# Reordering GpSimd and ScalarE work in the first step of a graph kernel, one flag branch, and announced loops

## The diff under test

In the first step GpSimd interpolates the level of tile f before it adds the column half, no longer after. ScalarE makes two of the four level sums of the next tile after the first and third group of weight copies; the other two stay behind the copies. The two branches on the flag become one outer branch with the exact path nested in it. Every loop is opened by a helper that asks for an announcement of its back edge (`hint_back_edge=True`); the bounds and bodies of the loops are the same.

```diff
+        def loop(eng, first, end):
+            return nc.Fori(first, end, engines=bass.OrderedEngineSet([eng.engine]), hint_back_edge=True)
...
             def first_step(f, odd):
+                guess(0, f, odd)
                 add_columns(f, 1, 2 * f + 2)
-                guess(0, f, odd)
                 add_columns(f + 1, 0, 2 * f + 3)
...
                     def between(k):
                         if s == 0 and new and k in (1, 3):
                             split_hi(0, f + 1, k // 2)
+                        if s == 0 and new and k in (0, 2):
+                            sum_above(s, nxt, k // 2)
...
                     if s == 0 and new:
-                        for k in range(K):
+                        for k in range(2, K):
                             last = sum_above(s, nxt, k)
                         last.then_inc(sums_ready, 1)
...
-                with v.If(worst > 8191):
-                    exact_path(e, win, target[:, odd:odd + 1])
-                    if s == 1:
-                        keep_last_equals(e, win)
-                if s == 0:
-                    with v.If(worst > 0):
-                        keep_last_equals(e, win)
+                with v.If(worst > (0 if s == 0 else 8191)):
+                    if s == 0:
+                        with v.If(worst > 8191):
+                            exact_path(e, win, target[:, odd:odd + 1])
+                    else:
+                        exact_path(e, win, target[:, odd:odd + 1])
+                    keep_last_equals(e, win)
...
-                with v.Fori(2, HALF - 1) as j:
+                with loop(v, 2, HALF - 1) as j:
                     frame(2 * j, 0, taken=3)
                     frame(2 * j + 1, 1, taken=3)
...
```

More of the change, by code:

```diff
@@ L341, in _ @@
                 step0(i)
-            with sp.Fori(3, T - 1) as i:
+            with loop(sp, 3, T - 1) as i:
                 step0(i, i - 3)
@@ L406, in _ @@
             step1(3)
-            with sp.Fori(4, T) as f:
+            with loop(sp, 4, T) as f:
                 step1(f)
@@ L448, in _ @@
                 layer(1)
-                with sp.Fori(1, HALF - 1) as j:
+                with loop(sp, 1, HALF - 1) as j:
                     layer(2 * j, (0, j))
@@ L591, in _ @@
             add_columns(0, 0, 1)
-            with pool.Fori(0, HALF - 1) as j:
+            with loop(pool, 0, HALF - 1) as j:
                 first_step(2 * j, 0)
@@ L597, in _ @@
             add_columns(T - 1, 1, 2 * T)
-            with pool.Fori(0, HALF) as j:
+            with loop(pool, 0, HALF) as j:
                 second_step(2 * j, 0)
@@ L668, in take_xt @@
                     act.wait_ge(wq_split, 1)
-                with act.Fori(0, HALF) as j:
+                with loop(act, 0, HALF) as j:
                     for b in range(2):
@@ L756, in _ @@
                 frame(1, 1)
-                with act.Fori(1, HALF - 1) as j:
+                with loop(act, 1, HALF - 1) as j:
                     frame(2 * j, 0)
@@ L794, in _ @@
                 layer(3)
-                with act.Fori(2, HALF) as j:
+                with loop(act, 2, HALF) as j:
                     layer(2 * j, (0, j))
@@ L879, in apply @@
             def apply(dst, src):
-                with v.Fori(0, T) as t:
+                with loop(v, 0, T) as t:
                     ts(dst[:, t, :], src[:, t, :], mean[:, t, 0:1], rstd[:, bass.ds(t, 1)], ALU.subtract, ALU.mult)
@@ L905, in projections @@
                     v.wait_ge(pt_made, T)
-                with v.Fori(0, HALF) as j:
+                with loop(v, 0, HALF) as j:
                     for b in range(2):
@@ L970, in exact_path @@
                 v.drain()
-                with v.Fori(0, EXACT):
+                with loop(v, 0, EXACT):
                     v.tensor_tensor(mid, lf[:, 0:1], hf[:, 0:1], ALU.add)
@@ L1398, in _ @@
                 layer(1)
-                with v.Fori(1, HALF) as j:
+                with loop(v, 1, HALF) as j:
                     layer(2 * j, (0, j))
@@ L1442, in projections @@
                 middle = (HALF + 1) // 2
-                with pe.Fori(1, middle) as j:
+                with loop(pe, 1, middle) as j:
                     for b in range(2):
@@ L1447, in projections @@
                     pe.wait_ge(m0_in[1], 32)
-                with pe.Fori(middle, HALF) as j:
+                with loop(pe, middle, HALF) as j:
                     for b in range(2):
@@ L1634, in _ @@
                     frame(f, f % 2, ready=f)
-                with pe.Fori(2, HALF - 1) as j:
+                with loop(pe, 2, HALF - 1) as j:
                     frame(2 * j, 0)
@@ L1678, in _ @@
                 adjacency(pass_no, 3)
-                with pe.Fori(2, HALF) as j:
+                with loop(pe, 2, HALF) as j:
                     for odd in range(2):
```

## The computation

```python
def _adj_from_feats(Xa, W1, W2, W3):
    logits = (Xa @ W1) @ W2 @ (Xa @ W3).T / TAU
    idx = jnp.argsort(-logits, axis=1)
    vals = jnp.take_along_axis(logits, idx, axis=1)
    csum = jnp.cumsum(jax.nn.softmax(vals, axis=1), axis=1)
    k_i = jnp.sum(csum < P_NUC, axis=1) + 1          # P_NUC = 0.9
    ...                                              # keep the first k_i of each row
    return jax.nn.softmax(jnp.where(keep, logits, -jnp.inf), axis=1)
...
Rf = S / jnp.clip(S.sum(axis=1, keepdims=True), 1e-12)
Rb = S / jnp.clip(S.sum(axis=0), 1e-12)[:, None]
for s in range(STEPS):                               # STEPS = 2
    A = _adj_from_feats(Xa, W1, W2, W3)
    Xf, Xb, Xa = Rf @ Xf, Rb @ Xb, A @ Xa
    Z = Z + (Xf @ U1[s] + Xb @ U2[s] + Xa @ U3[s])
...                                                  # then three more products with the graph
```

## Baseline

| what | value |
| --- | --- |
| median of three runs | 3337.24 us |
| profiled execution | 3337.68 us |
| its span in the profile | 3335.6 us |
| mean granted TensorE clock | 0.925 of full speed |
| TensorE matmul busy | 2708.0 us (81%) |
| VectorE busy | 2375.8 us (71%) |
| ScalarE busy | 1879.7 us (56%) |
| GpSimd busy | 567.8 us (17%) |

### Its profile

How to read it: one execution, slowest core, us unless ns; L and a number is a source line. 1 busy time by engine, 2 the same in 40 slices (tenths; PEclk the granted TensorE clock), 3 DMA queues, 4 the chain that set the end, 5 groups by cost and what they waited for, 6 DMA issues and landing times.

```text
span 3335.6 us, 60625 instructions
## 1 busy us (share of the span) xinstructions
PE 2708.0 (81%) x19762; PEld 1972.0 (59%) x19762; DVE 2375.8 (71%) x5883; ACT 1879.7 (56%) x1852; POOL 567.8 (17%) x1211
## 2 busy tenths in 40 slices
PE   0757777777777627898898888999869999999899
PEld 0345555556556404555555555555558887888788
DVE  4477777677777568777778877777867776677555
ACT  1567677667767367777777777777232222333333
POOL 0132332233233012122222211222000000000000
PEclk9979899889899768999999999999989999999999
DMA  4123222322232201222222222222613333554565
GB/s 150 41 84 116 98 85 90 111 97 85 85 116 77 84 7 45 75 68 72 66 73 76 66 76 67 75 71 75 199 61 115 121 119 116 163 165 163 172 212 169
DMA packets 205208, 334.39 MB, mean 100 GB/s; under 512 B 93664, under 2 KB 151776, under 8 KB 205024
## 3 DMA queue, kind: packets, MB, share of 16 engines
q1 hardware_dynamic: 205024, 332.51, 30.7%
HBM read 240.84 MB, written 60.95 MB: 90 GB/s over the span
## 4 chain that ended last, share of the span: by engine, by line
issue 41%; PE 28%; POOLq 12%; DVE 9%; DVEq 4%; POOL 3%; ACT 1%; DMA 1%; SPq 1%; ACTq 0%
PE acc L1574 4%; PE acc L1575 4%; PE acc L1576 4%; PE acc_z L1574 3%; PE acc_z L1576 3%; PE acc_z L1575 3%; DVEq L1120 2%; POOLq L528 2%; POOL wide L507 2%; DVE cand L1034 2%; POOLq L517 1%; DVE pb L1028 1%; PE acc_p L1579 1%; PE acc_p L1580 1%; PE acc L1579 1%
## 5 line engine op out<-in xcount | busy, mean ns | idle before, releaser
L650 ACT ACTIVATE pt<-acc 128x512 f16<-128x512 f32 (+1 forms) x416 | 225.8, 543 | 331.7 <-PE acc L1503 204.0
L1574 PE MATMUL acc<-m0h,a_h 128*128 128x257 f16 (+1 forms) x1352 | 372.4, 275 | 34.6 <-issue 28.3
L1526 PE MATMUL acc_p<-m0h,pt 128*128 128x257 f16 x1352 | 378.8, 280 | 0.5 <-ACTq L662 0.5
L1574 PE MATMUL acc<-wide,a_h 128*128 128x512 f16 (+1 forms) x1014 | 369.6, 364 | 8.2 <-DVE wide L1370 8.2
L1528 PE MATMUL acc_p<-m0h,pt 128*128 128x257 f16 x1352 | 376.2, 278 | 0.0
L1527 PE MATMUL acc_p<-m0l,pt 128*128 128x256 f16 x1352 | 374.6, 277 | 0.0
L1576 PE MATMUL acc<-m0h,a_l 128*128 128x257 f16 (+1 forms) x1352 | 370.7, 274 | 0.0
L1575 PE MATMUL acc<-m0l,a_h 128*128 128x256 f16 x1352 | 369.7, 273 | 0.0
L1575 PE MATMUL acc<-wide,a_h 128*128 128x512 f16 (+1 forms) x1014 | 368.8, 364 | 0.0
L1576 PE MATMUL acc<-wide,a_l 128*128 128x512 f16 (+1 forms) x1014 | 366.3, 361 | 0.0
L696 ACT ACTIVATE dump<-e,minus_one 128x3327 f16<-128x3327 f32 x104 | 319.1, 3068 | 5.8 <-issue 1.9
(11 more groups left out here) (333 smaller groups left out, 6791.3 us busy)
## 6 DMA issues: line engine op xcount, KB each, us to landing
a<-adj_t SPq DMA_DIRECT2D x104, 832.0 KB, 4.5
pt<-adj_t SPq DMA_DIRECT2D x52, 832.0 KB, 4.5
da_h<-a_h SPq DMA_DIRECT2D x52, 416.0 KB, 2.6
da_l<-a_l SPq DMA_DIRECT2D x52, 416.0 KB, 3.4
a_h<-da_h SPq DMA_DIRECT2D x52, 416.0 KB, 3.3
a_l<-da_l SPq DMA_DIRECT2D x52, 416.0 KB, 3.9
a<-adj_n SPq DMA_DIRECT2D x26, 832.0 KB, 4.6
pt<-adj_n SPq DMA_DIRECT2D x26, 832.0 KB, 4.7
```

The lines of the kernel that those rows point to most:

```text
L650: act.activation(pt[:, half, 4 * g:4 * g + blocks(g), :].rearrange("p t c -> p (t c)"), wt[g % 2][:, 0:w], ACT.Copy, scale=SCALE_P).then_i ...
L1526: mm(acc_p[:, 0:D + 1], ph, m0h[:, kt, 0:D + 1], start=kt == 0, stop=False)
L1574: mm(acc[:, 0:width], wh, mh, start=(pass_no > 1 and kt == 0), stop=False)
```

## Measured

New time over old: 0.9822, so faster.

The changed kernel takes 3277.44 us (median of four runs, 3277.3 to 3279.31) against 3337.43 us before it: a ratio of 0.9822, 95% interval 0.9805 to 0.9839. It is 60 us faster. The profiled execution took 3277.4 us with a span of 3274.7 us.

What follows compares the result with a forecast made beforehand. VectorE's chain was taken to set the first step's pace. Gross 147 us (level 75, back edges 54, branch 18) less 50 for late copies and 20 for the column half gave 77 us: 3262 us, range 3205 to 3325.

Steps and rivals of the forecast that it cites:

- the two large gains: First step: VectorE's level wait removed, 75 us at most over some 25 frames; loop back edges hidden, 54 us.
- The gain from the branch: VectorE behind the flag, first step: one skipped branch instead of two may give 0.7 us a frame, 18 us.
- the two amounts that the prediction took back: First step: 50 us for VectorE waiting on later weight copies, 20 us for GpSimd's addition starting with the threshold's first pass.
- the hidden back edge: First step's loop: VectorE loses 5.44 us every second frame; about ten are 54 us if the announcement hides them.
- The wait for the level: First step: VectorE idles 3.32 us while GpSimd adds before interpolating; some 25 frames at 3 us, 75 us at most.
- the column half (GpSimd's addition of 3.71 us): First step: now behind the interpolation, it may start with the threshold's first pass; costs 0.8 us a frame, 20 us.
- The late copies: First step: two 3.25 us sums delay the last weight copy and work behind it; VectorE waits 2 us a frame, 50 us.
- Nothing in the second step: Second step: about 5 us lost per back edge, but logits come from a nearly always busy TensorE; counted as no gain.
- The way to the slower side: First step: announcement hides nothing, addition collides for 3.7 us, copies stall TensorE; 25 frames lose about 1 us, 3362 us; slower 0.10.

## Review

### Why the prediction was right

Predicted were 3262 us, a gain of 75 us, and a range of 3205 to 3325; measured 3277.44 us, a gain of 60 us. Direction and place (the first step alone) held, and so did the two large gains, from the loops' back edges and from the earlier level. The gain from the branch did not come, and the two amounts that the prediction took back were both wrong in size, to opposite sides.

**The main cause is the hidden back edge.** VectorE had idled 5.4 to 5.7 us at each of the nine back edges of the first step's loop, between its last adjacency operation and the next logits. With the loops announced and nothing else, the idle time there fell from 50.3 to 3.2 us and the kernel took 3298.0 us: 39 of the 60 us; the other 21 us came with the three other parts together. In the changed kernel the idle time fell as far (to 3.1 us); no run took the announcement out of that one. The prediction put 54 us on this term, for ten back edges. It is no wait for TensorE: in the stretch that ended at 888.08 us, the logits that VectorE read next had been made 32 us before. Nor is it TensorE's clock, granted at a mean of 0.90 of full speed in the first step before and 0.93 after: VectorE's waits for logits from TensorE were 3.4 us in that whole step. The Trainium skill's page "Runtime: NRT & Kernel Launch", section "Instruction fetch mechanics", says that a taken branch whose target is not among the instructions at hand stalls the engine until they are fetched. The trace agrees: before, two instruction packets of 8 KB each start in each of the nine stretches, and with announced loops, alone or with all the rest, no instruction packet starts between 340 and 970 us, where the same DMA queue had moved 44. That these were VectorE's instructions follows from the times alone. Why an announced loop needs none at all is not shown.

**The wait for the level went, and most of it was lost again.** The prediction took 75 us at most for 25 frames; the wait fell from 94.2 to 18.0 us, of which 16 us are the first frame's, so this term was right. The prediction then took 0.8 us a frame, 20 us, for the column half (GpSimd's addition of 3.71 us) that moves beside the threshold's first pass. This is the step that failed, by size: the 26 passes took 148.3 us instead of 95.8, and a 128x1 operation behind the maxima 9.0 us instead of 3.5, together 58 us of locked time, 2.3 us a frame. VectorE's two-operand operations and GpSimd's additions do not share, they take turns for whole instructions. In the frame at 811 us the addition started 0.9 us before the pass and ended at 813.82; the pass took 6.28 us and ended 3.5 us after the addition, near its own time of 3.69. With the column half held back until the pass is over, the pass took 3.69 us and the 128x1 operation 3.15 us instead of 0.14, to the moment at which the additions end; the kernel got 12 us slower, 3289.7 us. With the second half's addition cut to 52 of 1664 elements, both were back to their own times and the kernel took 3254.4 us. The Trainium skill states this on its page "SBUF — State Buffer", section "SBUF: two separate sides": the port pair of these two engines is an exclusive lock, taken for the whole instruction by whichever starts first, a VectorE operation with two inputs in that memory or a GpSimd one that reads it. The trace agrees in both directions: a pass of 6.28 us behind an addition, and an addition of 52 elements that takes 3.72 us behind a pass.

**The late copies cost nothing yet.** The prediction took 2 us a frame, 50 us, because two sums of 3.25 us stand before the last copies, the second split, attention and the next logits. In the changed kernel VectorE waits 3.1 us for the split and 2.5 us for logits in the whole step. The locked passes hide the rest, for with the addition made small, and nothing locked, the same two waits were 43 us; that the early sums cause them is argued from their place ahead of that work. So the two amounts that the prediction took back, 50 and 20 us, came as 6 and 58 us; that their sum was near is luck.

**The single branch gave nothing against the kernel before.** The prediction took 0.7 us a frame, 18 us. The idle time behind the flag was 44.9 us for 25 frames before and 45.7 us after. With announced loops and the two old branches it was 55.2 us: 2.06 to 2.17 us in most frames where the kernel before had 1.72 to 1.83, and 5.0 us instead of 1.9 in the first frame behind the loop. In the kernels with announced loops, the single branch and the full additions most frames had 1.69 to 1.77 us. So about 9 us of what the announced loops had added there are gone with the single branch; no run changed the branch alone.

**Order and early sums work only together.** The interpolation ahead of the column half without anything else took 3340.6 us, no faster than before; the changed kernel without the early sums took 3300.9 us, no faster than announced loops alone; the changed kernel with the old order took 3287.3 us, 10 us slower than with the new one, and most of its 11 us over announced loops alone is the idle time behind the flag (8.5 us). Without the early sums the pass starts ahead of the addition in half of the frames, and both additions then run into VectorE's next two-operand operation (73 us locked in all); with the old order, the column half itself delays the level.

**Nothing in the second step**, as predicted: VectorE's idle time at its loop ends fell there too (49.9 to 21.4 us), but its wait for TensorE's logits in the same tiles rose from 12.4 to 43.5 us, and the step took 1103.4 us instead of 1104.7. The way to the slower side did not come: the column half did collide with the threshold pass, for 2.0 us a frame of the 3.7 us feared, but the back edge was hidden.

### What to carry to other kernels

Look for idle time of "issue" before the first instruction of a loop trip on the engine that sets the pace, and for instruction packets of the DMA in the same stretch. Where the next work comes late from elsewhere anyway, as in the second step here, announcing the loop gained next to nothing (1.3 us). When work moves on GpSimd, ask which instructions of VectorE with two operands in SBUF it will now stand beside, and count whole instructions, not a share: even a 128x1 operation waits for the end of a 3.7 us addition. The places to put it are operations that were not held up beside an addition: here the one-operand maxima (4.34 us beside one addition or two) and the reads of logits from PSUM (0.69 us each beside the addition at 848.64 us before the change, and 0.69 us without one at 838 us after it). A freed wait is worth what the next one leaves: here 58 us of locked time hid 35 us of other waits.

### What the runs showed of the hardware that was not expected

- The lock does not depend on size: a GpSimd addition of 52 elements waited out a 3.68 us VectorE pass (3.72 us instead of 0.29), and a 128x1 VectorE operation waited 3.0 us for an addition already under way. No wait is listed for it; the instruction itself is longer.
- An announced loop is not free at its end. In all six kernels with announced loops VectorE idles 4.5 to 5.1 us behind the flag in the first frame behind the first step's loop, where the kernel before idles 1.9 us; in the changed kernel (1001.5 to 1006.5 us) an instruction packet starts at 1003.93 us within it.
- Announcing costs a little where a loop's body is one short instruction: the 26 subtractions of the first normalisation had 3.4 us of idle time between them before and 5.4 us after. The first threshold pass started at 174.2 to 175.0 us in the kernels with all loops announced, against 170.3 to 170.7 us in those without.
- Inside the loop announcing made two skipped branches dearer, by 0.34 us a frame, and no instruction packet lies there; why is open. The number of branches is not all that sets this time either: with the second half's addition made small, the same single branch idled 1.23 to 1.31 us a frame instead of 1.69 to 1.77.
